# Two more waits for GpSimd in a two-pass graph kernel

## What was changed

Before the gathers of group q, GpSimd gets a second wait. In pass one, from group 6 on, it waits until TensorE has signalled the queries of group q - 3. In pass two, from group 6 on and at even groups only, it waits until TensorE has signalled the edge weights of group q - 3. The waits on `msg_ready` and `g_used` stay.

```diff
@@ -480,6 +480,8 @@
                     pool.wait_ge(q_out, 16 * len(fours))
                 if q >= RING:
                     pool.wait_ge(msg_ready, q - RING + 1)
+                if q >= 6:
+                    pool.wait_ge(qe_ready, q - 2)
                 for k in real_tiles(q):
                     t = q * QT + k
                     nc.gpsimd.indirect_dma_start(
@@ -494,6 +496,8 @@
             for q in range(NQ):
                 if q >= RING:
                     pool.wait_ge(g_used, q - RING + 1)
+                if q >= 6 and q % 2 == 0:
+                    pool.wait_ge(w_mm, q - 2)
                 for k in real_tiles(q):
                     t = q * QT + k
                     nc.gpsimd.indirect_dma_start(
```

## The program it belongs to

```python
# layer 1, attention, 4 heads of 32
alpha = jnp.sum(q[dst] * k[src], axis=-1) / np.sqrt(C)
e = jnp.exp(alpha - m[dst])                      # m, z: per destination
msg = (e / z[dst])[:, :, None] * v[src]
out = jax.ops.segment_sum(msg, dst, num_segments=N)
# ... output layer, layer norms, MLP ...
# layer 2
h = silu(silu(emb @ mlp_w0 + mlp_b0) @ mlp_w1 + mlp_b1)
w = (h @ mlp_w2 + mlp_b2).reshape(-1, 4, MUL)    # edge weights
ss, vv = xs[senders], xv[senders]
m0 = w[:, 0] * ss                                # m1, m2, m3 alike
msg_s = jax.ops.segment_sum(mid_s, receivers, num_segments=num_nodes)
```

## Where the time went without the edit

| what | value |
|---|---|
| median of three runs | 2986.03 us (2982.78 to 2997.74) |
| profiled execution: time, span | 2984.13 us, 2982.3 us |
| TensorE matmul busy | 1870.8 us (63%) |
| VectorE busy | 1729.3 us (58%) |
| GpSimd busy | 1581.5 us (53%) |
| ScalarE busy | 1270.9 us (43%) |
| mean granted TensorE clock | 0.731 of full speed |
| chain of waits: largest share | "another core or an unknown queue" 17% |

### Profiler output for the unedited kernel

One profiled execution on the slowest core, in us unless ns is written; L12 is line 12 of the kernel. 1 busy time (PEld: TensorE's weight loads), 2 busy tenths in 40 slices (PEclk: granted clock), 3 DMA queues, 4 the chain that ended last, 5 costly groups with the idle time before them and its releaser, 6 DMA issues. The chain is left out here.

```text
span 2982.3 us, 37486 instructions
## 1 busy us (share of the span) xinstructions
PE 1870.8 (63%) x9754; PEld 1443.8 (48%) x9754; DVE 1729.3 (58%) x4978; ACT 1270.9 (43%) x3062; POOL 1581.5 (53%) x1617
## 2 busy tenths in 40 slices
PE   5254454554554555545567167777887777787887
PEld 4154444454443454444545045555555555555565
DVE  3455565554554554555666056666666666666678
ACT  1254454554554554544545033333433333333344
POOL 5355555555555555555203756666666666666640
PEclk8666665666666666666678588888888888888889
DMA  7355554454554555544301211111111111111110
GB/s 243 101 148 162 141 137 130 140 137 135 147 140 134 135 143 138 150 129 132 96 5 35 53 37 45 44 46 45 45 44 44 44 45 45 45 44 46 45 34 23
DMA packets 242688, 270.79 MB, mean 91 GB/s; under 512 B 46236, under 2 KB 201970, under 8 KB 241964
## 3 DMA queue, kind: packets, MB, share of 16 engines
q0 software_dynamic: 64224, 157.52, 19.6%
q1 hardware_dynamic: 173980, 105.40, 12.9%
q10 hardware_dynamic: 4272, 5.48, 0.5%
HBM read 256.06 MB, written 12.15 MB: 90 GB/s over the span
## 5 line engine op out<-in xcount | busy, mean ns | idle before, releaser
L485 POOL DMA_INDIRECT rows<-kv_tab,src_col x790 | 753.3, 954 | 663.8 <-DVE msg L1116 436.4
L499 POOL DMA_INDIRECT rows<-up_tab,src_col x806 | 806.4, 1000 | 476.9 <-DVE rows L1426 230.5
L1403 DVE TENSOR_TENSOR acc<-acc,ps 128x256 f32 x808 | 340.0, 421 | 386.4 <-remote 205.3
L742 PE MATMUL ps<-hotT,rows 128*128 128x128 f32 x3232 | 468.9, 306 | 74.2 <-DVE rows L1434 46.5
L742 PEld LDWEIGHTS ps<-hotT,rows 128*128 128x128 f32 x3232 | 462.2, 221 | 106.0 <-DVE rows L1434 66.3
L550 PE MATMUL ps<-qwin,hotT 128*128 128x128 f32 x1616 | 343.1, 375 | 241.4 <-DVE work L1097 113.6
L561 PE MATMUL ps<-hots,msg 128*128 128x128 f32 x1616 | 354.0, 374 | 212.9 <-issue 175.6
L550 PEld LDWEIGHTS ps<-qwin,hotT 128*128 128x128 f32 x1616 | 308.6, 281 | 280.6 <-issue 221.3
L561 PEld LDWEIGHTS ps<-hots,msg 128*128 128x128 f32 x1616 | 304.1, 274 | 241.4 <-issue 187.8
L1133 DVE TENSOR_TENSOR acc<-acc,ps 128x128 f32 x808 | 227.8, 282 | 250.3 <-remote 187.7
L813 ACT ACTIVATE hotT<-rel,consts 128x512 f32<-128x512 bf16 x202 | 145.3, 719 | 507.0 <-DMA qwin<-q_tab 323.0
(11 more groups left out here) (176 smaller groups left out, 2333.5 us busy)
## 6 DMA issues: line engine op xcount, KB each, us to landing
qwin<-q_tab SPq DMA_DIRECT2D x808, 64.0 KB
rel<-rel_far SPq DMA_DIRECT2D x202, 128.0 KB
rows<-up_tab,src_col POOLq DMA_INDIRECT x806
rows<-kv_tab,src_col POOLq DMA_INDIRECT x790
rows<-emb_rows SPq DMA_DIRECT2D x202, 16.0 KB
weights<-r_far SPq DMA_DIRECT2D x25, 128.0 KB
emb_rows<-weights SPq DMA_DIRECT2D x25, 128.0 KB
kv_tab<-rows ACTq DMA_DIRECT2D x12, 256.0 KB
```

What stands on the lines that cost most here:

```text
L485: nc.gpsimd.indirect_dma_start(kvr[:, q % RING, k, :], None, kv_tab, bass.IndirectOffsetOnAxis(src_col[:, t:t + 1].bitcast(U32), 0)).then_ ...
L499: nc.gpsimd.indirect_dma_start(upr[:, q % RING, k, :], None, up_tab, bass.IndirectOffsetOnAxis(src_col[:, t:t + 1].bitcast(U32), 0)).then_ ...
L742: mm = pe.matmul(ps[:, 4 + 2 * (q % 2) + k // 2, (2 * (k % 2) + m) * P:(2 * (k % 2) + m + 1) * P], left[:, q % 2, k, :], hot2[:, q % 2, k, ...
L1403: v.tensor_tensor(to, to, ps[:, 4 + 2 * (q % 2) + k // 2, (k % 2) * 256:(k % 2) * 256 + 256] .rearrange("p (m f) -> p m f", m=2), ALU.add) ...
```

## Timing with the edit

New time over old: 0.9537, so faster.

The changed kernel took 2848.72 us (median of 10 runs, 2825.24 to 2871.44) against 2985.02 us before, measured in turns with it: a ratio of 0.9537, 95% interval 0.9506 to 0.9567, so 136 us less. The profiled execution had a span of 2855.0 us against 2982.3 us, 127.3 us less.

What follows compares the result with a forecast made beforehand. Both passes were taken to run in a beat set by GpSimd's gathers and by held-up TensorE signals. Saving 50 us in each pass gave 2986 - 100, about 2885 us, with a range of 2730 to 3030 us.

Steps and rivals of the forecast that it cites:

- A stall ends when GpSimd runs dry: Pass two: TensorE's held-up signals get through once GpSimd's row of gathers ends; ScalarE's line 957 began after 8.80 us idle.
- GpSimd goes dry after at most eight gathers, pauses about 2 us, and a pair of groups costs 12 us: Pass two, new wait: eight gathers take 10.0 us, then about 2 us of pause, so 6.0 us per group.
- The 5.1 us that a group was said to cost GpSimd before: Pass two before: GpSimd's cost for a group of four gathers without the 230.5 us wait for VectorE's line 1426.
- So pass two saves 50 us, since each of 202 groups takes 6.0 us in place of 6.25: Pass two: a shorter beat in every group, 202 x 0.25 = 50 us saved.
- the full ring made the lead idle: Pass two: the ring is full, 16 groups ahead, when signals are late, so the gathers have no hurry.
- The same 50 us in pass one: Pass one: GpSimd waits 436.4 us for line 1116; the stop may come at every group, put at 50 us saved.
- The sum, 100 us: Both passes' savings together: 2986 - 100, about 2885 us.
- the steady beat: Both passes: time set by GpSimd's gathers plus held-up TensorE signals, about 6.25 us per group in pass two, falling to 6.0.
- The other side: the new signal comes later than the old one, and each pause grows: Pass one: some 65 pauses each grow by 2 us with no shorter stall, ending at 3115 us; chance of slower 0.25.

## Looking back

### Why the prediction was right, and where its sum was not

The main cause of the 136 us: a long uninterrupted row of GpSimd's gathers (less than 0.6 us apart) holds up the signals that TensorE raises, and the change makes the rows shorter, above all the first of each pass. Before, pass two opened with 76 gathers in one row, 95 us, in which VectorE got 4 groups done; after, with 24 gathers in 30 us, and 15 groups were done in the same 107 us. When the waits were left out of the first 16 groups, the kernel took 2915 us, against 2849 with the change, so that half of the gain was gone. When GpSimd paused on its own landings instead, asking nothing of TensorE, the kernel took 2730 us with rows of eight gathers, and with rows of up to sixteen the gain was gone entirely (1.008 of the time before). In pass two before, about half of TensorE's signals came over 1 us late, and none of those of ScalarE and VectorE.

Point by point:

- *A stall ends when GpSimd runs dry.* Right for the rows of twelve gathers that it was read from: in pass two before, signals raised in the first 8 us of such a row came at once (median delay 0.01 us, 116 signals), and nearly all of those raised later in it came over 1 us late, mostly within some 2 us of the row's end. Not right for the row of 76: one signal came 34 us late while the row still went on, and the next ones came only 11.3 us after its end.
- *GpSimd goes dry after at most eight gathers, pauses about 2 us, and a pair of groups costs 12 us.* Right in the parts, but for a few rows: 79 of 85 between 1640 and 2780 us had eight gathers, the others sixteen; the median pause was 2.44 us and the beat 12.2 us. (The 5.1 us that a group was said to cost GpSimd before is 5.2 by the numbers given for it; little hangs on that.)
- *So pass two saves 50 us, since each of 202 groups takes 6.0 us in place of 6.25.* This step failed. Between groups 32 and 180 a group took 6.32 us after and 6.35 before, some 4 us in all, and from group 16 to the end pass two lost 16.5 us: 21 groups at the end took 129.2 us against 107.1, where before GpSimd had finished 16 groups ahead and left the rest to run without gathers. What pass two did win, 72 us, came in its first 16 groups, of which the forecast said nothing. It saw that the full ring made the lead idle, and did not ask what filling the ring costs.
- *The same 50 us in pass one.* Mis-sized and half misplaced: the pass became 74 us shorter, 38 of them before group 16. Pass one's wait alone gave 78 us.
- *The sum, 100 us.* Measured 136. That the total came near was luck: of the 100 us forecast in the steady beat some 19 came (behind group 16 pass one won 35.7 and pass two lost 16.5), and the 110 us won at the two starts, which the forecast left out, made up for the rest.
- *The other side: the new signal comes later than the old one, and each pause grows.* It did not happen. In pass one the median pause between rows fell from 5.70 to 3.24 us, and GpSimd's wait for the ring from 436.4 to 227.0 us. That signals which arrive sooner also free the ring sooner would explain it, but no run shows this by itself.

That the record of a matmul does not show when its signal arrives is the trap in reading this trace: TensorE's rows look done, and the wait is put down to "remote". The Trainium skill, page "Perfetto Trace Analysis", section "Summary: the profiler window per engine type", says that TensorE's window closes at an estimated end and leaves the spreading of the semaphore out; here that end and the start of the reader lie up to 53 us apart (a matmul that ended at 1671.66 by its record, and its reader that began at 1724.92).

Three things stay open.

- Why a row holds up signals was not settled. The gathers' traffic was no heavier before: the share of DMA time in the first 107 us of pass two was 0.19 before and 0.18 after. Nor did their transfers fall behind: in the row of 76 the last packet of a gather ended 1.2 to 2.2 us after the gather's record, no later at the end of the row than at its start. But a pause stops GpSimd's issuing and lets its transfers run out at once, and no run told the two apart.
- A matmul's recorded end is modelled, so the records do not tell whether its signal alone was late or its result too.
- How long a pause has to be was not measured by itself. Behind rows of eight, pauses of 2.3 us mostly let the signals through. At the start of pass two, behind a first row of 24, pauses of 1.8 us between rows of eight did not; between rows of four, pauses of 1.8 to 3.0 us did; and with the change, where the first pause was 9.8 us, the signals held up by that row had come before the next row began.

### What to carry to other kernels

Where a prefetch on GpSimd runs far ahead by many small indirect DMAs, look at its longest uninterrupted row, above all at the one that fills an empty ring, and at whether readers of TensorE's results wait for "remote" while it lasts. A lead of 16 groups was worth 22 us at the end of pass two; fetching it in one row cost 72 us at its start. Cutting the rows needs no signal of another engine: a wait for GpSimd's own landings every eight gathers took the ratio to 0.9135, but at four the pauses themselves set the pace (1.10) and at sixteen nothing was left of the gain.

### What the runs showed of the hardware

- TensorE's signals depend on what GpSimd does. In pass two before, signals raised in the first 8 us of a row of twelve gathers (0.95 us each, 0.30 us apart) arrived within a median of 0.01 us; those raised later came after 2.8 to 6.6 us, half of them within 1.98 us of the row's end. The harmless time is not the same everywhere: in pass one before, of the signals raised 4 to 8 us into a row 92% were over 1 us late. With rows of four gathers the mean delay in pass two was 0.12 us.
- ScalarE's and VectorE's signals were not held up: none of 932 in pass two before came over 1 us late.
- The backlog outlives a very long row: after the one of 76 gathers ScalarE was let go 11.3 us after the row's end (1713.6 to 1724.92), while no gather ran. Within the row a signal came 34 us late (1634.65 to 1668.82).
- TensorE's granted clock followed the stalls: a mean of 0.55 of full speed, so mostly the lower of its two levels (1.2 GHz), in the first 107 us of pass two before, in which TensorE mostly waited (matmuls busy for 30.3 us), and 0.81 in the first 107 us after (81.1 us).
